# The delta-rule stage on 32x32 tiles: compact grams, an inverse by doubling, and a 128x32 scan with outputs issued within it

## The chip, the cores and the metric

The kernel runs on the 8 cores of one Trainium2 chip. Each core works through the whole network for its own sequence of 512 tokens (one of eight in the batch); the cores exchange nothing. The metric is the device time in microseconds of the slowest core.

## What is computed

The network is a chain of eight stages on a 512x128 activation. The first is a delta-rule attention with 4 heads of 32. In the reference, cut to what matters here (`q`, `k` normalised per head, `v` and `kb = k * beta` scaled by `beta`, everything cut into 16 chunks of 32 tokens):

```python
q = silu(_causal_dwconv(x @ Wq, conv_q)); k, v = ...   # 4 taps per channel
T = where(tri, 0.0, -(kb @ swapaxes(k, -1, -2)))
for i in range(1, chunk):
    T = T.at[..., i, :].add(einsum('...j,...jl->...l', T[..., i, :], T))
T = T + eye(chunk); u = T @ v; w = T @ kb
def step(S, xs):
    qi, ki, ui, wi = xs
    attn = where(fmask, 0.0, qi @ swapaxes(ki, -1, -2))
    u2 = ui - wi @ S
    oi = qi @ S + attn @ u2
    return (S + swapaxes(ki, -1, -2) @ u2, oi)
fs, fl = _fir(vh, fir_short), _fir(vh, fir_long)       # 3 and 31 taps
```

`T` is the inverse of a unit lower triangular 32x32 matrix per head and chunk, 64 of them. The scan over chunks is sequential in `S` (32x32 per head). `fs`, `fl` and the scan's output are then mixed by a small router. The other seven stages (attentions, feed-forward and expert layers) are not touched.

## The kernel before

The program is written engine by engine; the engines meet at semaphores. Each stage is a list of parts, and after each part every engine drains and waits for the other three (L603, L604), so parts never overlap. The delta stage has the parts norm, solve, scan and mix. SyncE loads everything in one written order (L615 to L629): what norm needs, then what solve, mix and the later stages need. Activations are kept with channels on the 128 partitions (4 heads of 32) and tokens along the free axis, 4 tiles of 128 tokens. A 32-bit matmul appears in the trace as two records, each with its own weight load; a transpose as one.

**solve** (PE L1251 to L1319, VectorE L1863 to L1902, ScalarE L2287 to L2330). Convolution taps are folded into the weights: VectorE multiplies `de_w` by the taps (L1985), and PE does 3 x 4 shifted matmuls of 512 columns plus one for beta. ScalarE applies Silu, squares q and k; PE sums over heads, the inverse root is found by a Newton step, spread and transposed back by PE; VectorE forms `k_T`, q, `vb_T` and `kb_T` (L1870 to L1875). PE transposes three of them to token order. Then, for two token tiles at a time (`tp`), 8 blocks of 128x128 (4 heads x 2 tiles) are worked: the gram and its transpose, both full 128x128 although only the four 32x32 blocks of the diagonal matter (masks of size 128x128 remove the rest), and the inverse by doubling in four levels, in two halves of four blocks. A level is

```python
m = mm(part(4 + x, k), gram_T[:, k, :], X[:, k, :])     # L1302
mm(part(2 * x, k), XT[:, k, :], Ym[:, k, :])            # L1308
m = mm(part(2 * x + 1, k), Ym[:, k, :], XT[:, k, :])    # L1310
```

with a mask between (L1895) and additions to `X` and `XT` after (L1901, L1902), all 128x512. Then u and w are formed. Beside this, ScalarE makes the 32 later products of the FIR filters (`product`, four buffers) and POOL adds each to its sum (L2443), one after another.

**scan** (PE L1321 to L1357, VectorE L1904 to L1918). The state is one 128x128 matrix, block diagonal by head. For each of 16 chunks PE multiplies w by the state, VectorE subtracts from u (L1914), PE adds k times u2 into PSUM, VectorE copies that through a mask back to the state (L1918). The product of state and q, the own scores and the own outputs are issued by PE between these, in the order of L1341 to L1355. ScalarE evacuates each tile's output. Before the first chunk VectorE clears the state (L1970) and PE its bank (L1420).

**mix** follows, and after it a part that prepares the later stages (`late_ready`).

## Time and profile before

| | |
|---|---|
| median of 3 runs | 947.19 us (946.91 to 948.2) |
| span of the profiled execution, slowest core | 946.5 us |
| spans of the 8 cores | 933.9 to 946.5 us |
| time of the profiled execution itself | not listed apart from its span |
| busy: PE, PE weight loads, VectorE, ScalarE, POOL | 87%, 47%, 48%, 34%, 10% |
| norm, solve, scan, mix of the delta stage | 0 to 16.5, to 120, to 163.5, to 206.4 us |

The span runs from the first to the last instruction of one core. Matmuls overlap each other, so a busy PE says little of how full it is; a record's mean duration holds latency that the next one hides, and the pitch of a group is its busy time over its count. The granted clock is TensorE's share of full speed. Source lines of PE are mostly L640, a helper, and those of ScalarE L2026.

### The profile page before, as it was taken

The page shows a single profiled execution, that of the slowest core. Times are in us where ns is not written, and L with a number is a line of the kernel's source. Part 1 is how long each engine was busy: PE and PEld are TensorE (multiplying, and loading weights), DVE is VectorE, ACT ScalarE, POOL GpSimd, SP SyncE. Part 2 cuts the span into 40 slices and gives each one's busy share as a digit, 9 for nine tenths or more (in the row PEclk, how much of TensorE's full clock was granted, in tenths as well). Part 3 has the DMA queues.
Part 4 walks back from the last instruction along what each step waited for, and adds up shares of the span by engine and source line. Part 5 has one row for each costly group of instructions (what it writes and reads, how often), then busy time and mean ns, then how long its engine had stood idle before and what let it go on. Part 6 is the DMA issues. An engine that isn't in the chain of part 4 may idle for free.

```text
span 946.5 us, 9896 instructions; the slowest of 8 cores (933.9 to 946.5 us)
## 1 busy us (share of the span) xinstructions
PE 826.9 (87%) x3779; PEld 442.8 (47%) x3779; DVE 457.6 (48%) x899; ACT 323.7 (34%) x488; POOL 96.6 (10%) x112
## 2 busy tenths in 40 slices
PE   5788888946999797998899978898999989789998
PEld 2477855422444333564344433475444445543443
DVE  1165522164786263663588354453343226944322
ACT  1353201300466312453346630443502235534121
POOL 0064600020100000100100000200100032100000
PEclk9777955776999898999999989999799987999999
DMA  7940000000000000000000000200000000000000
GB/s 179 267 138 2 1 1 1 0 0 1 0 1 1 1 0 1 1 1 1 0 1 1 1 1 0 90 1 1 1 0 1 0 1 1 1 1 1 0 1 11
DMA packets 10404, 16.79 MB, mean 18 GB/s; under 512 B 3890, under 2 KB 6964, under 8 KB 9844
## 3 DMA queue, kind: packets, MB, share of 16 engines
q1 hardware_dynamic: 10356, 16.16, 6.0%
q8 instruction: 30, 0.49, 0.2%
q14 instruction: 18, 0.15, 0.1%
HBM read 15.89 MB, written 0.26 MB: 17 GB/s over the span
## 4 chain that ended last, share of the span: by engine, by line
PE 63%; DVE 13%; issue 5%; ACT 4%; POOL 1%; POOLq 0%; ACTq 0%; DVEq 0%; PEldq 0%
PE banks L640 58%; DVE work L1588 5%; ACT work L2026 1%; ACT L2026 1%; PE banks L784 1%; POOL work L2401 1%; PE banks L675 1%; PE banks L744 1%; ACT sq L2026 1%; DVE hT L1466 1%; PE banks L790 0%; DVE delta L1918 0%; PE banks L660 0%; ACT km L2026 0%; POOLq L603 0%
## 5 line engine op out<-in xcount | busy, mean ns | idle before, releaser
L2026 ACT ACTIVATE work<-banks 128x512 f32<-128x512 f32 (+8 forms) x266 | 175.9, 679 | 281.0 <-PE banks L640 273.7
L640 PE MATMUL banks<-work,weights 128*128 128x512 f32 (+3 forms) x440 | 213.0, 612 | 7.3 <-DVE work L1798 2.3
L640 PE MATMUL banks<-delta 128*128 128x128 f32 (+7 forms) x700 | 120.7, 359 | 19.8 <-DVE delta L1918 5.9
L640 PEld LDWEIGHTS banks<-work,weights 128*128 128x128 f32 (+2 forms) x440 | 80.7, 193 | 105.6 <-issue 87.6
L1588 DVE TENSOR_REDUCE work<-banks 128x1 f32<-128x512 f32 (+3 forms) x192 | 113.3, 621 | 28.6 <-PE banks L640 27.4
L640 PEld LDWEIGHTS banks<-delta 128*128 128x128 f32 (+2 forms) x700 | 91.2, 223 | 48.3 <-issue 27.9
L640 PE MATMUL banks<-km,qs 128*128 128x512 f32 (+5 forms) x224 | 95.2, 451 | 7.9 <-DVE work L1588 2.7
L1856 DVE TENSOR_TENSOR work<-work,banks 128x512 f32<-128x512 f32 x64 | 44.0, 688 | 100.5 <-ACT work L2026 76.9
L640 PE MATMUL banks<-hT,weights 128*128 128x512 f32 x156 | 82.4, 638 | 2.0 <-ACT work L2026 1.2
L640 PE MATMUL banks<-qa,km 128*128 128x512 f32 (+5 forms) x256 | 72.0, 375 | 0.4
L640 PE MATMUL banks<-work 128*32 128x512 f32 (+8 forms) x778 | 66.9, 404 | 4.0 <-ACT work L2026 3.8
L640 PEld LDWEIGHTS banks<-km,qs 128*128 128x128 f32 x224 | 41.7, 191 | 52.0 <-DVE work L1588 34.8
L640 PE MATMUL banks<-zeros_b 128*128 128x512 bf16 (+1 forms) x247 | 61.4, 351 | 1.2 <-DVE delta L1970 1.2
L640 PEld LDWEIGHTS banks<-qa,km 128*128 128x128 f32 x256 | 43.7, 195 | 14.8 <-ACT work L2026 5.7
L640 PEld LDWEIGHTS banks<-hT,weights 128*128 128x128 f32 x156 | 30.6, 203 | 40.7 <-issue 34.4
L2026 ACT ACT_TABLE_LOAD x30 | 38.5, 1283 | 30.6 <-PE banks L640 20.1
L2443 POOL TENSOR_TENSOR delta<-delta 128x512 f32<-128x512 f32 x32 | 42.0, 1311 | 37.1 <-ACT delta L2026 32.5
L2428 POOL CAST km<-ks 32x512 fp32r<-32x512 f32 x32 | 19.5, 609 | 210.5 <-DVE ks L1581 109.8
L640 PEld LDWEIGHTS banks<-zeros_b 128*128 128x128 bf16 x247 | 24.6, 111 | 34.5 <-issue 25.1
L2026 ACT ACTIVATE delta<-banks 128x512 f32<-128x512 f32 (+3 forms) x20 | 9.6, 489 | 88.9 <-PE banks L640 80.8
L640 PE MATMUL banks<-xT,center 128*128 128x512 f32 x16 | 13.6, 943 | 29.5 <-POOLq L603 18.6
L2026 ACT ACTIVATE delta<-delta 128x512 f32<-128x512 f32 (+4 forms) x43 | 27.4, 661 | 24.4 <-POOL delta L2443 16.1
(259 smaller groups left out, 802.2 us busy)
## 6 DMA issues: line engine op xcount, KB each, us to landing
weights<-in_mo_gate SPq DMA_DIRECT2D x1, 2048.0 KB
weights<-in_mo_up SPq DMA_DIRECT2D x1, 2048.0 KB
weights<-in_mo_down SPq DMA_DIRECT2D x1, 2048.0 KB, 8.3
weights<-in_ff_w SPq DMA_DIRECT2D x1, 1024.0 KB
delta<-in_de_taps SPq DMA_DIRECT2D x1, 768.0 KB, 6.9
delta<-in_levels SPq DMA_DIRECT2D x1, 320.0 KB, 5.5
delta<-in_band_qk SPq DMA_DIRECT2D x1, 320.0 KB
delta<-in_band_kq SPq DMA_DIRECT2D x1, 320.0 KB
```

The costliest lines, as they stand in the source:

```text
L640: return pe.matmul(o, lhsT, rhs, start=start, stop=stop, skip_group_check=True)
L675: m = pe.transpose(mi[:, t * P:(t + 1) * P], ln_y[:, t:t + 1].broadcast_to([P, P]), ident[:, :])
L744: m = pe.transpose(mi[:, t * P:(t + 1) * P], mst[:, g % 2, t, :], ident[:, :])
L784: m = pe.transpose(mi[:, t * P:(t + 1) * P], cs[:, g % 2, t * P:(t + 1) * P], ident[:, :])
L1466: dve.tensor_tensor(h, hc[:, :], mi[:, :], ALU.mult).then_inc(sig["ln_done"], 1)
L1588: dve.tensor_reduce(mx[:, g % 2, n:n + 1], s1[:, i % 2, 0:e - a], AX.X, ALU.max)\
L1856: dve.tensor_tensor(act_m[:, u % 3, :], sg_early[:, u, :] if u < EARLY else sg[:, u % 2, :], six[2 * (u % 2) + 1], ALU.mult)\
L2026: return act.activation(o, i, fn, **k)
L2401: pool.tensor_tensor(by_head(pn[:, u % 2, :]), by_head(ex[:, n % 3, 0:L]), bc(den[:, u % 2, :], 2, BLK), ALU.mult)\
L2428: pool.tensor_copy(km[rows, g % 3, j, :], ks[rows, g, :].bitcast(F32)).then_inc(sig["km_pool"], 1)
L2443: pool.tensor_tensor(f3[:, n, :], f3[:, n, :], products[:, i % 4, :], ALU.add)\
```

## The change

The convolution is done as one projection each for q, k and v (`de_w` unscaled); ScalarE evacuates it times the last tap, and VectorE adds the three earlier taps from PSUM, shifted (nine operations). The grams of all 64 blocks are 32x32 matmuls, placed so that chunk-in-tile is on the partitions and tile, head and column lie along the free axis: 128x512 words hold all 64 (`gram_T`, `X`). The inverse is by doubling in the same four levels, for all 64 blocks together; the masked grams of the levels are made ahead (`gram_joins`, by VectorE and POOL). To multiply 64 blocks, one operand is spread into zeroed block-diagonal buffers (`spread_X`, `spread_Y`), half by VectorE and half by ScalarE. VectorE's 32x32 transpose turns X, u and k. In the scan the state is 128x32 (a head's rows on its 32 partitions), w and k are spread block-diagonally per chunk (`spread_w`, `spread_k`), every state is kept, and the outputs of chunk c - 5 are issued after chunk c's update as 32x32 matmuls; those of the last five chunks follow. The own scores are all made before the levels. The scan belongs to the solve part now, so that the barrier between them is gone. POOL starts the FIR additions after three of its `join` operations and masks the scores between the eighth and ninth addition. SyncE loads one 128x224 constant in place of the level, causal and head-block masks, and the taps unrepeated. The two filler counts of the solve go from (3, 5) to (2, 3).

The diff, cut to its core, the outer indentation of the functions taken off:

```diff
...
-    a["de_taps"] = np.stack([n(s + "conv_" + c).T for c in "qkv"]).reshape(1, -1).repeat(P, 0)
+    a["de_taps"] = np.concatenate([n(s + "conv_" + c) for c in "qkv"], 1)
...
-solve_loads = ["de_w", "de_wb", "head_sel", "level0_T", "levels", "de_fir"]
+solve_loads = ["de_w", "de_wb", "head_sel", "tri", "de_fir"]
...
-FILL_SOLVE, FILL_MIX, FILL_KEYS = (3, 5), (3, 10, 8, 5), 9
+FILL_SOLVE, FILL_MIX, FILL_KEYS = (2, 3), (3, 10, 8, 5), 9
...
+AHEAD, BESIDE, BEHIND = 4, 1, 5
+
+def join(engine, n):
+
+    return engine.tensor_tensor(gram_joins[:, n, :].rearrange("p (a k) -> p a k", k=CHUNK), gram_T.rearrange("p t h k -> p (t h) k"),
+                                bc(joins[n], 1, NC), ALU.mult)
...
-        for t in range(CONV):
-            m = mm(six[c], w_tap[:, c, t, :], hT[:, t:t + L], start=(t == 0), stop=(t == CONV - 1))
-        m.then_inc(sig["conv_ready"], 1)
-    mm(six[3], dw["de_wb"], h).then_inc(sig["conv_ready"], 1)
+        mm(banks[:, c, :], dw["de_w"][:, c * P:(c + 1) * P], h).then_inc(sig["conv_ready"], 1)
+    mm(banks[:, 3, :], dw["de_wb"], h).then_inc(sig["conv_ready"], 1)
...
+    pe.wait_ge(*due("beta_step", 1))
+    pe.wait_ge(*due("qk_done", 2))
+    def grams(held_in, left, right):
+        for t in range(NT):
+            for c in range(CHUNKS):
+                for n in range(DH):
+                    r, tok = rows_of(n), slice(t * P + c * CHUNK, t * P + (c + 1) * CHUNK)
+                    m = mm(banks[rows_of(c), held_in[n], t * CHUNK:(t + 1) * CHUNK], left[r, tok], right[r, tok])
+        m.then_inc(sig["gram_ready"], 1)
+    def own_scores():
+        for c in range(NC):
+            for n in range(DH):
+                r, tok = rows_of(n), slice(c * CHUNK, (c + 1) * CHUNK)
+                m = mm(banks[r, HEADS + n, tok], k_T[r, tok], q_T[r, tok])
+        m.then_inc(sig["at_ready"], 1)
+    def turn_X():
+        for t in range(NT):
+            m = pe.transpose(banks[:, TURN, t * P:(t + 1) * P], X[:, t, :, :].rearrange("p h k -> p (h k)"), ident[:, :])
+        m.then_inc(sig["xt_ready"], 1)
+    grams(range(HEADS, HEADS + DH), kb_T, k_T)
+    pe.wait_ge(*due("qk_done", 3))
+    grams(TURNED_GRAM, k_T, kb_T)
+    pe.wait_ge(*due("xa_ready", 1))
+    pe.wait_ge(*due("gram_done", 2))
+    turn_X()
     pe.wait_ge(*due("qk_done", 4))
+    for src, bank in ((kb_T, STATE_TERM), (vb_T, UPDATE)):
         for t in range(NT):
+            m = pe.transpose(banks[:, bank, t * P:(t + 1) * P], src[:, t * P:(t + 1) * P], ident[:, :])
         m.then_inc(sig["tok_ready"], 1)
+    own_scores()
+    for n in range(1, LEVELS + 1):
+        half = CHUNK // 2
+        pe.wait_ge(*due("xb_ready", 4 * n))
+        pe.wait_ge(*due("joined", n))
+        for t in range(NT):
+            for x in range(DH):
+                m = mm(banks[rows_of(x), PAIR, t * CHUNKS * half:(t + 1) * CHUNKS * half],
+                       gram_joins[:, n - 1, (t * DH + x) * CHUNK:(t * DH + x + 1) * CHUNK],
+                       upper(spread_X[:, t, x, :, :], n))
+        m.then_inc(sig["y_ready"], 1)
+        pe.wait_ge(*due("yb_ready", 4 * n))
+        pe.wait_ge(*due("xt_done", n))
+        if n == 1:
+            pe.wait_ge(*due("tok_done", 2))
+        for t in range(NT):
+            for c in range(CHUNKS):
+                m = mm(banks[rows_of(c), UPDATE, t * DH * half:(t + 1) * DH * half], XT[:, t, c, :],
+                       spread_Y[:, t, c, :, :].rearrange("p h k -> p (h k)"))
+        m.then_inc(sig["z_ready"], 1)
+        if n < LEVELS:
+            pe.wait_ge(*due("xa_ready", n + 1))
+            turn_X()
+    pe.wait_ge(*due("xb_ready", 4 * (LEVELS + 1)))
+    for src, bank in ((kb_tok, PAIR), (vb_tok, UPDATE)):
+        for t in range(NT):
+            for x in range(DH):
+                m = mm(banks[rows_of(x), bank, t * P:(t + 1) * P], src[:, t, rows_of(x)],
+                       spread_X[:, t, x, :, :].rearrange("p c k -> p (c k)"))
+        m.then_inc(sig["wu_ready"], 1)
+    def outputs(c):
+        tok = slice(c * CHUNK, (c + 1) * CHUNK)
+        if c:
+            for n in range(DH):
+                r = rows_of(n)
+                mm(banks[r, HEADS + n, tok], states[r, c, :], q_T[r, tok], start=False, stop=False)
+        for n in range(DH):
+            r = rows_of(n)
+            m = mm(banks[r, HEADS + n, tok], u2[r, c, :], within[r, c, :], start=(c == 0), stop=(c == NC - 1))
+        return m
...
+    for c in range(NC):
+        if c == 0:
+            pe.wait_ge(*due("ub_ready", 1))
+        else:
+            if c == 1:
+                pe.wait_ge(*due("wb_ready", 4))
+            pe.wait_ge(*due("S_ready", c))
+            at = (c % 2) * DK
+            mm(banks[:, STATE_TERM, at:at + DK], spread_w[:, c, :, :].rearrange("p h k -> p (h k)"), states[:, c, :])\
+                .then_inc(sig["ws_ready"], 1)
+            pe.wait_ge(*due("u2_ready", c))
+        if c < NC - 1:
+            mm(banks[:, TURN, 0:DK], spread_k[:, c, :, :].rearrange("p h k -> p (h k)"), u2[:, c, :], start=(c == 0),
+               stop=False).then_inc(sig["su_ready"], 1)
+        if c >= BEHIND:
+            if c == BEHIND:
+                pe.wait_ge(*due("at_masked", 1))
+            outputs(c - BEHIND)
+    for c in range(NC - BEHIND, NC):
+        m = outputs(c)
+    m.then_inc(sig["o_ready"], 1)
...
-    dve.wait_ge(*due("silu_ready", 4))
+    for c in range(3):
+        dve.wait_ge(*due("acc_ready", c + 1))
+        for back in range(1, CONV):
+            if back > 1:
+                dve.wait_ge(*due("conv_step", 3 * c + back - 1))
+            tap = CONV * c + CONV - 1 - back
+            dve.scalar_tensor_tensor(qkv_s[:, c, back:L], banks[:, c, 0:L - back], conv_w[:, tap:tap + 1],
+                                     qkv_s[:, c, back:L], ALU.mult, ALU.add).then_inc(sig["conv_step"], 1)
+    dve.wait_ge(*due("beta_raw", 1))
...
+    gram = banks[:, HEADS:HEADS + DH, 0:P].rearrange("p h (t k) -> p t h k", t=NT)
...
+    dve.wait_ge(*due("gram_ready", 1))
+    dve.tensor_tensor(X, gram, everywhere(below_diagonal), ALU.mult).then_inc(sig["x_step"], 1)
+    dve.wait_ge(*due("x_step", 1))
+    dve.tensor_tensor(tiles_X, tiles_X, bc(eye, 1, NC), ALU.add).then_inc(sig["xa_ready"], 1)
+    dve.wait_ge(*due("xa_ready", 1))
+    dve.wait_ge(*due("gram_done", 2))
+    join(dve, 0).then_inc(sig["joined"], 1)
...
+    for n in range(1, LEVELS + 1):
+        dve.wait_ge(*due("y_ready", n))
+        pair = banks[:, PAIR, 0:L // 2].rearrange("p (a k) -> p a k", a=NC)
+        for x in range(2):
+            r = rows_of(x)
+            dve.tensor_copy(spread_Y.rearrange("p t c h k -> p (t c) h k")[r, :, x, :], pair[r, :, :])                            .then_inc(sig["yb_ready"], 1)
+        spread_keys(n - 1)
+        dve.wait_ge(*due("z_ready", n))
+        update = packed(banks[:, UPDATE, 0:L // 2], n)
+        dve.tensor_tensor(upper(tiles_X, n), upper(tiles_X, n), update, ALU.add).then_inc(sig["xa_ready"], 1)
+        if n < LEVELS:
+            for c in range(2):
+                r = rows_of(c)
+                block = upper(blocks_X[r, :, c, :], n)
+                dve.tensor_tensor(block, block, update[r, :, :, :], ALU.add).then_inc(sig["xb_ready"], 1)
+    dve.wait_ge(*due("xa_ready", LEVELS + 1))
+    dve.transpose(turned_X, X.rearrange("p t h k -> p (t h k)")).then_inc(sig["turned"], 1)
...
+    dve.wait_ge(*due("wu_ready", 2))
+    dve.transpose(u2.rearrange("p c k -> p (c k)"), banks[:, UPDATE, :]).then_inc(sig["ub_ready"], 1)
+    for c in range(NC):
+        if c:
+            at = (c % 2) * DK
+            dve.wait_ge(*due("ws_ready", c))
+            if c == 1:
+                dve.wait_ge(*due("ub_ready", 1))
+            dve.tensor_tensor(u2[:, c, :], u2[:, c, :], banks[:, STATE_TERM, at:at + DK], ALU.subtract)\
+                .then_inc(sig["u2_ready"], 1)
+        if c < NC - 1:
+            dve.wait_ge(*due("su_ready", c + 1))
+            dve.tensor_copy(states[:, c + 1, :], banks[:, TURN, 0:DK]).then_inc(sig["S_ready"], 1)
...
+def first_products():
+    act.wait_ge(*due("values_ready", 1))
+    for n in range(2):
+        product(f3[:, n, :], n, 0).then_inc(sig["first_taps"], 1)
+def later_products(first, last):
+    for i in range(first, last):
         if i >= 4:
             act.wait_ge(*due("product_added", i - 3))
         product(products[:, i % 4, :], *LATER_TAPS[i]).then_inc(sig["product_ready"], 1)
 
 def solve(kind):
+    act.wait_ge(loaded_solve, n_solve)
     for c in range(3):
         act.wait_ge(*due("conv_ready", c + 1))
+        tap = CONV * c + CONV - 1
+        f(qkv_s[:, c, :], banks[:, c, :], ACT.Copy, scale=conv_w[:, tap:tap + 1]).then_inc(sig["acc_ready"], 1)
     act.wait_ge(*due("conv_ready", 4))
+    f(beta_t, banks[:, 3, :], ACT.Tanh, scale=0.5).then_inc(sig["beta_raw"], 1)
+    for c in range(2):
+        act.wait_ge(*due("conv_step", 3 * (c + 1)))
+        f(qkv_s[:, c, :], qkv_s[:, c, :], ACT.Silu).then_inc(sig["silu_ready"], 1)
     act.wait_ge(*due("silu_ready", 2))
     f(qk_sq, qkv_s[:, 0:2, :], ACT.Square).then_inc(sig["squared"], 1)
+    act.wait_ge(*due("conv_step", 9))
+    f(qkv_s[:, 2, :], qkv_s[:, 2, :], ACT.Silu).then_inc(sig["silu_ready"], 1)
     deviation(cx[:, 64:64 + 2 * NT * DH], 2 * NT * DH, 1e-6)
+    first_products()
+    later_products(0, AHEAD)
+    act.wait_ge(*due("gram_ready", 2))
+    for n in (0, 2):
+        held = TURNED_GRAM[n]
+        f(gram_T[:, :, n:n + 2, :], banks[:, held:held + 2, 0:P].rearrange("p h (t k) -> p t h k", t=NT), ACT.Copy)                        .then_inc(sig["gram_done"], 1)
+    act.wait_ge(*due("xa_ready", 1))
+    act.wait_ge(blocks_zero, 4)
...
+    take_turned(1)
+    tiles = lambda bank: banks[:, bank, :].rearrange("p (t n) -> p t n", t=NT)
     act.wait_ge(*due("tok_ready", 2))
+    f(kb_tok, tiles(STATE_TERM), ACT.Copy).then_inc(sig["tok_done"], 1)
+    f(vb_tok, tiles(UPDATE), ACT.Copy).then_inc(sig["tok_done"], 1)
+    for n in range(1, LEVELS + 1):
+        act.wait_ge(*due("y_ready", n))
+        pair = banks[:, PAIR, 0:L // 2].rearrange("p (a k) -> p a k", a=NC)
+        for x in range(2, DH):
+            r = rows_of(x)
+            f(spread_Y.rearrange("p t c h k -> p (t c) h k")[r, :, x, :], pair[r, :, :], ACT.Copy).then_inc(sig["yb_ready"], 1)
+        later_products(AHEAD + BESIDE * (n - 1), AHEAD + BESIDE * n)
+        if n < LEVELS:
+            act.wait_ge(*due("xa_ready", n + 1))
+            for c in range(2, CHUNKS):
+                r = rows_of(c)
+                f(upper(blocks_X[r, :, c, :], n), upper(tiles_X[r, :, :], n), ACT.Copy).then_inc(sig["xb_ready"], 1)
+            take_turned(n + 1)
...
+    act.wait_ge(*due("at_ready", 1))
+    for n in range(DH):
+        r = rows_of(n)
+        f(within[r, :, :].rearrange("p c k -> p (c k)"), banks[r, HEADS + n, :], ACT.Copy).then_inc(sig["at_done"], 1)
+    later_products(AHEAD + BESIDE * LEVELS, len(LATER_TAPS))
...
     pool.wait_ge(*due("silu_ready", 3))
+    pool.wait_ge(prepared, 1)
     pool.tensor_copy(v_all[:, FIRL - 1:], qkv_s[:, 2, :]).then_inc(sig["values_ready"], 1)
 
+    pool.wait_ge(*due("gram_done", 2))
+    for n in range(1, LEVELS):
+        pool.wait_ge(*due("joined", n))
+        join(pool, n).then_inc(sig["joined"], 1)
     pool.wait_ge(*due("first_taps", 2))
     for i, (n, k) in enumerate(LATER_TAPS):
+        if i == AHEAD + BESIDE * LEVELS:
+            pool.wait_ge(*due("at_done", 4))
+            pool.tensor_tensor(within, within, bc(causal_T, 1, NC), ALU.mult).then_inc(sig["at_masked"], 1)
...
+for zero in (spread_X, spread_Y, spread_w, spread_k):
+    pool.memset(zero, 0.0).then_inc(blocks_zero, 1)
...
```

## Rows read from the trace of the kernel before

**Rows 1.** Windows by stage: us, busy of each engine, clock, DMA share, GB/s.
```profile
16.60:39.60 23.00, 19.32 (x58) 9.63 (x58) 3.82 (x8) 6.19 (x8) 0.61 (x1) 0.92 0.89 250
39.60:120.20 80.60, 65.65 (x492) 62.14 (x492) 43.32 (x64) 28.85 (x45) 41.95 (x32) 0.79 0.24 68
120.20:163.50 43.30, 36.60 (x161) 22.01 (x161) 13.28 (x49) 1.11 (x4) 0.00 (x0) 0.51 0.00 1
163.50:206.40 42.90, 35.68 (x110) 16.00 (x110) 14.67 (x36) 12.02 (x18) 0.00 (x0) 0.78 0.00 0
```

**Rows 2.** Timeline of one chunk of the scan, three narrow windows: start, us, engine.
```profile
125.69 0.18 PEld L640 LDWEIGHTS banks<-delta 128*32 128x32 f32 x2 [0.72 <-DVE delta L1918]
...
126.25 1.06 PEld L640 LDWEIGHTS banks<-delta 128*128 128x128 f32 x4 [0.38 <-issue]
126.36 0.28 DVE L1914 TENSOR_TENSOR delta<-delta,banks 32x128 f32<-32x128 f32 x1 [0.73 <-PE banks L640]
...
127.65 0.29 DVE L1918 TENSOR_TENSOR delta<-banks,delta 128x128 f32<-128x128 f32 x1 [0.48 <-PE banks L640]
128.00 0.13 PEld L640 LDWEIGHTS banks<-delta 128*32 128x32 f32 x1 [0.68 <-DVE delta L1918]
...
126.25 0.50 PEld L640 LDWEIGHTS banks<-delta 128*128 128x128 f32 x2 [0.38 <-issue]
```

**Rows 3.** Timeline, start of the solve.
```profile
16.65 1.76 DVE L1985 TENSOR_TENSOR delta<-delta 128x1536 f32<-128x1536 f32 x1 [0.20 <-PEq L603]
...
20.45 0.34 PEld L640 LDWEIGHTS banks<-hT,delta 128*128 128x128 f32 x1 [0.52 <-issue]
...
24.37 0.19 PEld L640 LDWEIGHTS banks<-hT,delta 128*128 128x128 f32 x1 [0.24 <-issue]
...
32.36 1.05 ACT L2026 ACTIVATE delta<-delta 128x1024 f32<-128x1024 f32 x1
...
39.59 0.69 DVE L1870 TENSOR_TENSOR delta<-delta,banks 128x512 f32<-128x512 f32 x1 [2.06 <-PE banks L1270]
```

**Rows 4.** Groups by shape, VectorE and ScalarE: busy us, mean ns of one, idle.
```profile
L1747 DVE TENSOR_TENSOR work<-work,weights 128x256 f32<-128x256 f32 x4 | 1.7, 426 | 0.1
...
L1964 DVE SCALAR_TENSOR_TENSOR delta<-delta,banks 128x512 f32<-128x512 f32 x1 | 0.7, 747 | 1.2 <-PE banks L1402 1.2
...
L1925 DVE COPY delta<-banks 32x512 f32<-32x512 f32 x1 | 0.7, 679 | 2.0 <-PE banks L640 2.0
...
L1811 DVE TENSOR_TENSOR work<-banks,weights 128x32 f32<-128x32 f32 x2 | 0.4, 192 | 3.5 <-PE banks L640 3.5
...
L2026 ACT ACT_TABLE_LOAD x30 | 38.5, 1283 | 30.6 <-PE banks L640 20.1 <-DVE work L1811 8.9 <-DVE work L1492 1.1
...
L2026 ACT ACTIVATE delta<-banks 128x512 f32<-128x512 f32 x11 | 6.6, 597 | 20.1 <-PE banks L640 12.0 <-PE banks L1276 8.1
...
L2026 ACT ACTIVATE delta<-banks 128x256 f32<-128x256 f32 x4 | 1.3, 381 | 24.0 <-PE banks L640 24.0
```

**Rows 5.** Groups by shape, 80 to 87 us.
```profile
L640 PE MATMUL banks<-delta 32*128 32x128 f32 x32 | 4.2, 376 | 0.0
...
L640 PE MATMUL banks<-delta 128*128 128x32 f32 x16 | 2.0, 278 | 0.8 <-DVE delta L1902 0.8
...
L640 PE MATMUL banks<-delta 128*32 128x128 f32 x16 | 0.7, 278 | 0.0
```

**Rows 6.** Groups at 824.5 to 825.1 us, and a window of 50 ns.
```profile
L640 PE MATMUL banks<-work 128*32 128x64 f32 x16 | 0.6, 222 | 0.0
...
82.10:82.15 0.05, 0.05 (x8) 0.05 (x10) 0.00 (x0) 0.00 (x0) 0.00 (x0) 1.00 0.00 0
```

**Rows 7.** Timeline of POOL, filter additions.
```profile
101.68 9.78 POOL L2443 TENSOR_TENSOR delta<-delta 128x512 f32<-128x512 f32 x7 [0.48 <-POOL delta L2443]
```

**Rows 8.** DMA issues: KB each, us to landing.
```profile
center<-in_center SPq DMA_DIRECT2D x1, 64.0 KB, 2.9
...
ident<-in_ident SPq DMA_DIRECT2D x1, 64.0 KB, 5.3
```

More of the change, by code:

```diff
@@ L105, in shape_constants @@
     c["lower_rank"] = np.tile((np.arange(8)[None, :] < np.arange(8)[:, None]).reshape(1, 64), (P, 1))
-    lev = np.zeros((5, P, P))
-    for n in range(5):
-        s = 1 << n
-        same = i[:, None] // (2 * s) == i[None, :] // (2 * s)
-        lev[n] = -(same & (i[:, None] % (2 * s) >= s) & (i[None, :] % (2 * s) < s)).astype(np.float64)
-    c["level0_T"] = lev[0].T
-    c["levels"] = lev.transpose(1, 0, 2).reshape(P, -1)
-    c["chunk_causal_T"] = ((i[:, None] // CHUNK == i[None, :] // CHUNK) & (i[:, None] <= i[None, :])).astype(np.float64)
+    row, col = np.arange(P)[:, None] % CHUNK, np.arange(CHUNK)[None, :]
+    below = -((row % 2 == 1) & (col == row - 1)).astype(np.float64)
+    joins = [-((row >> n + 1 == col >> n + 1) & (row >> n & 1 == 0) & (col >> n & 1 == 1)).astype(np.float64) for n in range(1, 5)]
+    c["tri"] = np.concatenate([below, row == col, row <= col, *joins], 1)
     st = np.zeros((P, 3, 32))
@@ L341, in hybrid_network @@
         dw["de_wr1_stats"] = D.take(4 * P, rows=32)
-        w_tap = D.take(3, CONV, P)
+        conv_w = D.take(dram["de_taps"].shape[1])
         inv_tau = D.take(DH)
@@ L509, in hybrid_network @@
             if s == "delta":
-                parts += [(s, "solve")] + [(s, "scan")] + [(s, "mix")]
+                parts += [(s, "solve")] + [(s, "mix")]
                 late_from = len(parts)
@@ L1272, in solve @@
+                grams(range(HEADS, HEADS + DH), kb_T, k_T)
[4 more added lines that the diff above has]
+                turn_X()
                 pe.wait_ge(*due("qk_done", 4))
-                for n, (src, bank) in enumerate(((k_T, six[4]), (vb_T, six[5]), (kb_T, six[2]))):
+                for src, bank in ((kb_T, STATE_TERM), (vb_T, UPDATE)):
                     for t in range(NT):
-                        m = pe.transpose(bank[:, t * P:(t + 1) * P], src[:, t * P:(t + 1) * P], ident[:, :])
+                        m = pe.transpose(banks[:, bank, t * P:(t + 1) * P], src[:, t * P:(t + 1) * P], ident[:, :])
@@ L1428, in masks_zeroed @@
                     pe.wait_ge(zeroed, 2)
-            run_parts(pe, dict(before_attend=masks_zeroed, before_solve=taps_ready, before_mix=mix_weights_ready, norm=norm, attend=attend, route=route, moe=moe, solve=solve, scan=scan, mix=mix,
-                                          before_scan=clear_state, late=late_ready))
+            run_parts(pe, dict(before_attend=masks_zeroed, before_solve=solve_ready, before_mix=mix_weights_ready, norm=norm, attend=attend, route=route,
+                               moe=moe, solve=solve, mix=mix, late=late_ready))
         @block.vector
@@ L2018, in late_ready @@
                 dve.sem_inc(prepared, 1)
-            run_parts(dve, dict(norm=norm, attend=attend, route=route, moe=moe, solve=solve, scan=scan, mix=mix,
-                                           before_scan=zero_state, before_solve=join_taps, before_mix=mix_constants, late=late_ready))
+            run_parts(dve, dict(norm=norm, attend=attend, route=route, moe=moe, solve=solve, mix=mix,
+                                before_solve=solve_ready, before_mix=mix_constants, late=late_ready))
         @block.scalar
@@ new lines, in solve @@
+                act.wait_ge(*due("turned", 1))
+                for c in range(2, CHUNKS):
+                    r = rows_of(c)
+                    f(blocks_X[r, :, c, :], turned_X[r, :].rearrange("p (a k) -> p a k", a=NC), ACT.Copy).then_inc(sig["xb_ready"], 1)
+                act.wait_ge(*due("wu_ready", 1))
+                for x in range(2, DH):
+                    r = rows_of(x)
+                    f(spread_w[r, :, x, :], banks[r, PAIR, :].rearrange("p (a k) -> p a k", a=NC), ACT.Copy).then_inc(sig["wb_ready"], 1)
@@ L2364, in late_ready @@
                 act.wait_ge(loaded_late, n_late)
-                act.wait_ge(prepared, 4)
+                act.wait_ge(prepared, 3)
                 act.wait_ge(zeroed_km, 3)
-            run_parts(act, dict(norm=norm, attend=attend, route=route, moe=moe, solve=solve, scan=scan, mix=mix,
+            run_parts(act, dict(norm=norm, attend=attend, route=route, moe=moe, solve=solve, mix=mix,
                                            before_mix=mix_constants, late=late_ready))
```

295 lines of the change are left out of this document (89 added, 206 removed).

## The prediction

> **What bounds the kernel now.** The windows by stage come first [rows 1]. The delta stage's solve and scan lie between 16.6 and 163.5 us. The scan's 43.3 us run at a granted clock of 0.51 with VectorE busy 13 us and PE 37 us: neither is full, so it is a chain. Its timeline shows the chain [rows 2]: w's product on PE, a subtraction on VectorE (L1914), the update on PE, a masked copy (L1918), next chunk. Sixteen chunks in 43.3 us are 2.7 us each, the shortest 2.31 (125.69 to 128.00). PE's other work (scores, outputs, L1325 to L1339) stands in PE's queue inside that chain. In the solve's 80.6 us PE is busy 66 and its weight loads 62: there PE itself is the bound, on 128x128 gram tiles whose contents are 32x32 blocks. Everything after 206.4 us is left alone, and parts are separated by barriers (L603), so what the solve and scan lose is lost from the span. The sum goes against this execution: its span is 946.5, the median 947.19, and no separate time of the execution is given; I carry the 0.7 us between them.
>
> **Start of the solve** [rows 3, 4]. Removed: the tap product (L1985, 1.76) and PE's wait for it, and 9 of 13 convolution matmuls. PE starts at 16.6 instead of 18.6. A 512-column matmul took two records of 0.86 us at first (a load and the gap behind it, 0.34 + 0.52) and 0.43 later. At the slow price the three projections end at 18.3, 20.0 and 21.7 and beta's at 23.4. VectorE's nine tap additions cost 0.75 + 0.03 each = 7.0 and run from 19.2 to 26.2; the half for q and k is done at 23.9, so ScalarE decides: table 1.28, Tanh 0.60, two Silu 1.3, the square 1.05 from 23.6, done at 28.0, where it was 33.4. From the square's end to the first use of its inverse root (L1870) it took 6.2 us (33.4 to 39.6), and none of that is edited: norm sums, square root, three Newton steps, spreading, transposes. k_T starts at 34.2 instead of 39.6. If the clock rises in the middle of the four matmuls, 1.5 us more is won.
>
> **Small matmuls.** The change sends 64 + 64 + 64 matmuls of 32x32 (two gram orders, own scores), 192 in all, 384 records. No row has this shape. Bounds per record: column tiles of 32 with 128 columns, 16 records in 0.7 us, and with 64 columns 0.64 us, both less 0.2 to 0.3 of latency of the last, so 28 ns [rows 5, 6]; within 50 ns eight are in flight on four tiles [rows 6], and if half of them are new in it that is 13 ns each. The other end is row tiles, 32 records in 4.2 us, 131 ns [rows 5]. I take 28, the nearest in shape (separate column tiles, loads hidden); ends 13 and 131. The gram group then costs 3.6 us where the old 128-column grams of half the tokens took 4.2 [rows 5]; at 131 ns it would be 16.8. The Trainium skill (TensorEngine Tiling (Array Packing), Instruction Overhead) gives every matmul about 60 cycles. By its figure, as an estimate, a record costs 50 ns at 1.2 GHz, and the sum would be some 20 us higher than mine, near case C below. The rows at 28 ns were taken at the full clock, and no row shows the half clock for this shape.
>
> **Grams to the first level.** k_T and kb_T are 1.4, PE starts at 35.6; 128 records 3.6 + 0.3 latency = 39.4; X masked and joined with the identity on VectorE, 2 x 0.7 (hidden under the second gram). Second gram done at 43.1, two 256-column copies on ScalarE 0.8 [rows 4]: 43.9. Then on PE, in order: 4 turning transposes 0.9, 8 token transposes 1.7 (128 columns where 512 took 0.86, so 0.21 each at the half clock), two changes of tile shape 0.6, own scores 3.6, latency: level one starts at 50.5. Beside it, hidden: join 0 and spreading X (VectorE 2.1, ScalarE 1.2 + 1.8 of copies) and POOL's three joins (4.3, to 48.3).
>
> **Levels.** Each: y, 32 records of 64 columns, 0.9 + 0.3; spreading it, two 256-column copies on each engine, 0.85; z 1.2; then VectorE adds to X and two blocks, 3 x 0.43. That is 4.6, the last 3.7 without blocks: 17.4 for four, to 67.9. Hidden beside z: the key transposes (0.7) and one filter product on ScalarE (0.72). If z came faster, the product would delay ScalarE's blocks. The tiles are added in place, and a waiting ScalarE holds back its next product but nothing else. The final 32x32 transpose of X on VectorE is not in any row; I price it as a 512-column operation (0.7; half as much if it streams like a copy from SBUF, twice if it passes over the data twice), and four such lie on the path or near it. Spreading the turned X is 1.4. So 70.0. w's product, 32 records of 128 columns at the half clock on four column tiles (0.21 / 4 each), takes 1.7 + 0.3: 72.0. u's product follows and ends at 73.7.
>
> **Two chains then run to the end.** (1) POOL's filter additions. They now begin only after gram_done and the joins, and only 8 of 32 are placed ahead of the mask. ScalarE copies w (1.2) and the four score banks (2.4), at_done is 75.7; the mask at the price of an addition 1.4; then 24 additions. Seven took 9.78 [rows 7], which is six pitches of 1.42 and a last addition of 1.27; ScalarE's product (0.72) fits in a pitch and runs up to three ahead, so POOL sets the rate. 24 x 1.42 = 34.1: **111.2**. Before, this chain lay wholly under the solve's PE work and cost nothing; its cover now is the scan. (2) The scan. w's two copies (0.68 each) are done before u's product; the 128x512 transpose on VectorE then ends at 74.4. A step: PE 0.67 to the subtraction (125.69 to 126.36), VectorE 0.19 for 32 columns where it had 0.28, handoff 0.06, twice: 1.85. From chunk 5 the outputs follow su in PE's queue, ahead of the next wait for S_ready: the two loads of 126.25 take 0.50, four take 1.06, so the next shape began 0.57 after the first; then 16 records 0.45, then back 0.33. Su to next w becomes 1.35 instead of 0.93: a step of 2.28. 0.9 + 4 x 1.85 + 10 x 2.28 + 4.3 for the last chunk and the six outputs behind (96 records 2.7, the rest latency) = 35.4, to 109.8, then two evacuations 1.35: 111.2. The two ends meet; 111.5 with the barrier, where mix began at 163.5. So 52.0 saved.
>
> **Edits priced at nothing.** Zeroing 7168 words a partition on POOL is hidden at the start, where POOL has nothing else to do in 16.6 us of loads and norm; it would have to take longer than those to show. Clearing the state (L1970, L1420) goes with the barrier before the scan, inside the 52. SP: 1.2 MB less is loaded ahead of the late weights, which nothing waits for. But ident, the last of the four that norm needs, took 5.3 us to land where center took 2.9 [rows 8], with the taps (1536 words a partition, 768 KB) queued behind; I give 0.5 for it (0 to 2.4). Sum: 947.2 - 52.0 - 0.5 = **894.7**.
>
> **Rivals.** (A) The scan outlasts POOL: if a change of shape or the outputs cost what the old step cost, 2.7 a chunk, the scan takes 43.3, ends at 119 and the time is 902. For it: PE's queue order; against: the outputs are a quarter of the old columns. (B) Small records at 13 ns and the clock up by the grams: 384 x 15 ns = 5.8 and 1.5, so 887; POOL's chain starts earlier by as much. (C) A feed limit on PE's queue: nothing in the trace holds PE at one record per 28 ns for more than 32 records, and a gram asks for 128. Priced at 62 ns a record, the mean of 13 and 112 (whole-array records, 16 in 2.0 us less latency [rows 5]). 34 ns more on 384 + 256 records is 22, on the scan's 256 another 8.7: 925. For it: late weights are still being loaded during the grams, and instructions come from memory too. The Trainium skill (TensorE: Matmul & The Clock Gate, Back-to-back issue gap) has 62 ns per matmul for decoding without hardware; by that rule it would be this case, and the 28 ns rows speak against it. (D) Slower: row tiles serialise, in grams, scores and outputs, since four row tiles ran little faster than one after another. At 131 ns the some 930 records on the path cost 103 ns more each, 96 us: 990. It turns the sign from 28 + 57 = 85 ns. Against: there the loads were 128 columns wide.
>
> **Chances.** Forecast 0.52, A 0.22, B 0.12, C 0.10, D 0.04. The range takes the forecast, A, B's near part and its own clock and pricing errors: 881 to 914. About 0.2% (1.9 us) is what a measurement can tell: faster 0.96, same 0.01, slower 0.03.
>
> **What would show it.** Right: k_T's product near 34; gram groups near 3.6 us; level pitch 4.6; POOL's last addition and the output copies within 2 us of each other near 111; the mix stage unchanged at 43. Wrong: gram groups of 8 us or more (C, D), VectorE's state copies over 2.5 us apart (A), POOL idle before the scan ends, or idle PE inside the gram groups.

## The result, and the profile after

| | before | after |
|---|---|---|
| median, us | 947.43 (946.91 to 948.2) | 905.63 (902.58 to 906.81) |
| ratio, 95% interval | | 0.9552 (0.9533 to 0.9571) |
| span of the profiled execution, slowest core | 946.5 | 903.7 (its time 905.47) |
| start of mix, median of the eight cores (range) | 162.6 (160.5 to 163.5) | 115.1 (114.5 to 116.1) |
| from there to the end of the span, median (range) | 776.3 (770.6 to 783.1) | 783.9 (772.4 to 789.0) |

The changed kernel is 41.8 us faster, and the forecast of 894.7 was 10.9 us too low. Start of mix is the first matmul of the mix part on PE. The chip was disturbed in most runs of the second group of experiments, so its kernels are read only up to the start of mix, and not by their times.

Windows by stage of the kernel after, core 5, the slowest; columns as in [rows 1]:

```profile
14.94:32.61 17.67, 11.79 (x37) 7.24 (x37) 8.51 (x15) 13.20 (x18) 0.61 (x1) 0.71 0.96 254
32.61:78.68 46.07, 23.78 (x728) 19.21 (x728) 19.77 (x37) 17.90 (x35) 13.47 (x11) 0.50 0.44 141
78.68:114.72 36.04, 22.73 (x308) 18.69 (x308) 7.05 (x32) 20.50 (x30) 31.41 (x25) 0.52 0.00 1
114.72:157.62 42.90, 39.33 (x101) 18.38 (x102) 12.06 (x30) 10.73 (x17) 0.00 (x0) 0.62 0.00 0
```

From the first use of the inverse root to the end of the solve took 80.6 us with PE busy in 65.7 of them [rows 1]; it now takes 46.1 and PE is busy for only 23.8. That is a surprise: PE was the bound, and the forecast still had it busy. In the third row POOL is busy 31.4 of 36.0 us. The last row covers the 42.9 us that were the whole mix before; at a clock of 0.62 (0.78 before) mix isn't done in them, and ends at 163.1.

Ahead of `k_T` PE sums q and k over the heads, with matmuls that the change doesn't touch (before, then after; the granted clock there is 1.00 before and 0.50 now, on every core):

```profile
33.46 1.95 PE L640 MATMUL banks<-delta 128*128 128x4 f32 x16 [0.98 <-ACT delta L2026]
...
24.86 3.57 PE L658 MATMUL banks<-delta 128*128 128x4 f32 x16 [4.95 <-ACT delta L2070]
```

Timeline, from `k_T` to the first level, PE, VectorE and POOL (after, core 5; `...` marks lines left out):

```profile
32.61 0.69 DVE L1905 TENSOR_TENSOR delta<-delta,banks 128x512 f32<-128x512 f32 x1 [2.06 <-PE banks L1285]
...
34.17 1.86 PE L658 MATMUL banks<-delta 32*32 32x32 f32 x160 [1.60 <-DVE delta L1907]
...
40.63 1.20 PE L658 MATMUL banks<-delta 32*32 32x32 f32 x96 [4.61 <-issue]
...
42.68 1.09 PE L1309 MATMUL banks<-ident,delta 128*128 128x128 f32 x4 [0.84 <-ACT delta L2070]
...
43.48 3.53 POOL L538 TENSOR_TENSOR delta<-delta 128x512 f32<-128x512 f32 x3 [17.41 <-DVE delta L538]
43.56 1.92 PE L1321 MATMUL banks<-ident,delta 128*128 128x128 f32 x8
...
45.41 0.53 PE L658 MATMUL banks<-delta 32*32 32x32 f32 x20
...
48.27 2.48 PE L658 MATMUL banks<-delta 32*32 32x32 f32 x127 [2.34 <-issue]
54.62 0.65 PE L658 MATMUL banks<-delta 128*32 128x64 f32 x13 [3.87 <-issue]
```

160 records of 32x32 run in 1.86 us, 11.6 ns each, at the half clock. Then PE stands still three times for "issue", 4.61 + 2.34 + 3.87 = 10.8 us. No engine ends these waits: `k_T` and `kb_T` were ready. Between stops PE does 96 + 4 + 8 + 20 = 128 records, and then 128 again (127 shown); the last 19 shown of these are already the first level's y product, which began at 49.91, so the third stop falls inside it. The DMA view, cut into short windows, has a packet of another queue before each restart (columns: packets, MB, share of 16 engines; the windows are 38.3 to 39.4, 39.4 to 45.2 and 45.2 to 47.2 us):

```profile
q1 hardware_dynamic: 350, 0.27, 88.7%
q8 instruction: 1, 0.02, 5.1%
...
q1 hardware_dynamic: 369, 1.96, 106.1%
...
q1 hardware_dynamic: 48, 0.57, 96.5%
q8 instruction: 1, 0.02, 5.5%
```

One instruction packet (16 KB) in 38.3 to 39.4, PE restarts at 40.63; one in 45.2 to 47.2, PE restarts at 48.27; the third in 52.1 to 53.2, restart at 54.62. So 128 matmul records with their 128 weight loads come per packet. All eight cores have the three stops, together 10.3 to 12.0 us. Meanwhile the loads' queue takes nearly all of the engines: the late weights.

Levels, the turned X, and w's product:

```profile
58.90 1.08 PE L658 MATMUL banks<-delta 128*32 128x64 f32 x32
...
63.64 1.08 PE L658 MATMUL banks<-delta 128*32 128x64 f32 x32
...
72.04 0.71 DVE L1945 STREAM_TRANSPOSE delta<-delta 128x512 f32<-128x512 f32 x1
...
74.14 3.64 PE L658 MATMUL banks<-delta 128*32 128x128 f32 x64 [2.63 <-ACT delta L2070]
```

The pitch of a level (from one y or z product to the same one of the next level) is 4.74 us, and from PE's restart at 54.62 to the end of the four it is 17.4. The scan, two consecutive steps, and its end:

```profile
87.19 1.55 PE L658 MATMUL banks<-delta 128*128 128x32 f32 x12 [0.28 <-DVE delta L1964]
87.86 0.19 DVE L1968 COPY delta<-banks 128x32 f32<-128x32 f32 x1 [0.72 <-PE banks L658]
...
88.78 0.19 DVE L1964 TENSOR_TENSOR delta<-delta,banks 128x32 f32<-128x32 f32 x1 [0.73 <-PE banks L658]
...
89.03 1.57 PE L658 MATMUL banks<-delta 128*128 128x32 f32 x20 [0.28 <-DVE delta L1964]
...
89.70 0.19 DVE L1968 COPY delta<-banks 128x32 f32<-128x32 f32 x1 [0.72 <-PE banks L658]
...
100.68 13.93 POOL L2527 TENSOR_TENSOR delta<-delta 128x512 f32<-128x512 f32 x10
...
105.67 1.50 PE L658 MATMUL banks<-delta 32*32 32x32 f32 x96 [0.28 <-DVE delta L1964]
...
107.24 1.39 DVE L1972 COPY delta<-banks 32x512 f32<-32x512 f32 x2 [1.63 <-PE banks L658]
...
114.73 2.07 PE L658 MATMUL banks<-delta 128*128 128x512 f32 x2 [7.56 <-POOLq L621]
```

State copies are 1.84 us apart (87.86 to 89.70), where a chunk took 2.7 on average (16 in the 43.3 us of [rows 1]). The group of PE at 89.03 holds the update, a chunk's outputs and the next w product, x20, and the copy that follows isn't later for it. PE is done at 107.17, the output copies on VectorE at 108.6 and on ScalarE at 111.0; POOL adds until 114.61 (ten additions in 13.93, the pitch of 1.41 as in [rows 7]), and PE waited 7.56 us for it. The last output copy ends 3.6 us before POOL.

### The profile page after: what moved, and what is told of

Read it like the earlier page. It is cut to its first block, busy times and chain, and to the rows that moved or that the text cites. A ratio compares the mean times of both kernels' runs of the same rounds, so it can differ in the third digit from the quotient of the medians.

```text
span 903.7 us, 10586 instructions; the slowest of 8 cores (886.9 to 903.7 us)
## 1 busy us (share of the span) xinstructions
PE 771.3 (85%) x4141; PEld 397.8 (44%) x4141; DVE 432.3 (48%) x862; ACT 338.0 (37%) x511; POOL 105.7 (12%) x120
## 4 chain that ended last, share of the span: by engine, by line
PE 67%; DVE 14%; issue 8%; ACT 5%; POOL 4%; POOLq 1%; DMA 0%; ACTq 0%; SPq 0%; DVEq 0%; PEldq 0%
PE banks L658 61%; DVE work L1614 5%; POOL delta L2527 3%; ACT L2070 2%; ACT work L2070 2%; PE banks L693 1%; ACT delta L2070 1%; PE banks L802 1%; POOL work L2477 1%; DVE hT L1492 1%; ACT sq L2070 1%; PE banks L762 1%; POOLq L621 1%; PE banks L808 1%; PE banks L1309 0%
## 5 line engine op out<-in xcount | busy, mean ns | idle before, releaser
L658 PE MATMUL banks<-delta 32*32 32x32 f32 (+7 forms) x1072 | 67.4, 297 | 38.9 <-issue 10.8
L658 PEld LDWEIGHTS banks<-delta 32*32 32x32 f32 (+2 forms) x1072 | 46.1, 166 | 59.7 <-issue 26.8
L658 PE MATMUL banks<-work 128*32 128x512 f32 (+8 forms) x778 | 66.8, 404 | 4.0 <-ACT work L2070 3.8
L2070 ACT ACTIVATE delta<-delta 128x512 f32<-128x512 f32 (+6 forms) x56 | 34.3, 635 | 30.5 <-POOL delta L2527 13.0
L658 PEld LDWEIGHTS banks<-work 128*32 128x32 f32 (+2 forms) x778 | 20.1, 116 | 25.7 <-ACT work L2070 12.0
```

Of the source, the lines that this page charges most:

```text
L658: return pe.matmul(o, lhsT, rhs, start=start, stop=stop, skip_group_check=True)
L2070: return act.activation(o, i, fn, **k)
```

## The experiments

From the traces two theories came. **P**: POOL's additions alone set the end of the solve, from the mask on. **F**: between 34 and 55 us PE waits for its own instructions, which stand behind the late weights (the loads for later stages) in the DMA engines. All starts of mix below are medians of the eight cores.

**The changed kernel again**, with the kernels of the same group.

> The changed kernel once more, as the base of this group. Both theories: about 905 us (902 to 907). In the profile three stalls of PE with no releaser but issue, of 2 to 5 us each, in the grams and own scores, and PE idle some 7 us before the mix stage while POOL ends its additions.

907.04 us (0.9573, 0.9554 to 0.9592), start of mix 115.9; the three stops are there on every core, and so is PE's wait for POOL. Its profiled execution takes 53.5 to 56.2 us from the start of mix to the next norm where the first profile had 55.1 to 61.7, at the same code.

**POOL's additions ahead of its joins.**

```diff
-        AHEAD, BESIDE, BEHIND = 4, 1, 5
+        AHEAD, BESIDE, BEHIND = 8, 2, 5
...
-                pool.wait_ge(*due("gram_done", 2))
-                for n in range(1, LEVELS):
-                    pool.wait_ge(*due("joined", n))
-                    join(pool, n).then_inc(sig["joined"], 1)
...
+                    if i == AHEAD:
+                        pool.wait_ge(*due("gram_done", 2))
+                        for m in range(1, LEVELS):
...
```

> POOL adds eight products before its joins and sixteen before the mask instead of none and eight (AHEAD 8, BESIDE 2, joins placed at addition AHEAD); no other work changes. Theory 1 (POOL's chain of 24 additions at 1.41 us after the mask ends the solve, 7.4 us behind the scan's PE work): 16 additions are left, 22.7 us, the chain ends some 11 us earlier and the scan with its evacuations becomes the end, so 5 to 6 us are saved: about 899.5. Rival (the end of the solve is set by PE's scan, POOL's last additions are beside it): no change, 905.

899.94 us (0.949, 0.9471 to 0.9508), start of mix 111.2, 4.7 earlier, although the first state copy came 0.9 later (81.2 after 80.3). On core 0 POOL ends at 106.1 and PE's outputs last:

```profile
109.04 1.50 PE L658 MATMUL banks<-delta 32*32 32x32 f32 x96 [0.28 <-DVE delta L1964]
110.61 1.20 ACT L2070 ACTIVATE delta<-banks 32x512 f32<-32x512 f32 x2 [9.43 <-PE banks L658]
...
112.11 1.22 PE L658 MATMUL banks<-delta 128*128 128x512 f32 x1 [1.57 <-DVEq L621]
```

PE now waits 1.57 us, for VectorE. P holds; the scan became the end after 4.7 us.

**The late weights held back** until the own scores are issued.

```diff
+            sp.wait_ge(*due("at_ready", 1))
             for k in LATE_CONSTS:
```

> SyncE holds the loads for the later stages back until the own scores are done (a wait on at_ready before the late constants). Theory 1 (the three PE stalls, 10.8 us together, are PE waiting for its next instructions, whose fetch stands behind the weight loads on the DMA engines): the stalls shrink to under 1 us each and the gram section shortens by 8 to 10 us, the end by as much: about 896. Rival (the stalls are PE's own, for instance from many small tiles or a fetch that is slow by itself): stalls unchanged, time unchanged at 905, or later if the weights then arrive late for the second stage.

893.81 us (0.9422, 0.94 to 0.9445), start of mix 104.9, 11.0 earlier. Core 5:

```profile
33.80 1.85 PE L659 MATMUL banks<-delta 32*32 32x32 f32 x160 [1.60 <-DVE delta L1908]
37.37 1.21 PE L659 MATMUL banks<-delta 32*32 32x32 f32 x96 [1.71 <-issue]
...
42.14 1.99 PE L659 MATMUL banks<-delta 32*32 32x32 f32 x147
45.02 0.45 PE L659 MATMUL banks<-delta 128*32 128x64 f32 x13 [0.89 <-issue]
```

The stops of 4.61, 2.34 and 3.87 became 1.71, none and 0.89. By the median of the cores they sum to 2.5 us where the changed kernel again had 11.7, which is 9.2 of the 11.0. Some of the rest is that PE also runs faster between stops: 147 records in 1.99 us where 20 and 127 took 0.53 and 2.48. F holds. From the start of mix on it took 777.8 by the median, against 778.6 of the changed kernel again, so the later loads cost nothing there.

**Both.**

> Both edits, additions first and late loads held back. If both theories hold the savings add: 905 - 5.5 - 9 = about 890. If the additions ahead of the joins delay the joins once the grams come earlier, 2 to 4 us of it are lost again.

890.61 us (0.937, 0.9312 to 0.9429), start of mix 99.0, 16.9 earlier where the two edits alone gave 4.7 and 11.0: the savings add, as expected. Its executions lie between 881.5 and 895.2, a wide spread for a base. POOL ends 4.9 to 6.1 us before mix on each core, so this is the base on which the terms of the scan show.

**Outputs all behind the scan** (16 chunks behind instead of 5), on that base.

> Base: the version with POOL's additions started earlier and the late weight loads held back (890.6 us, 0.937 of before), where TensorE and not POOL ends the solve. Edit: all 16 chunks' outputs are issued behind the last chunk of the scan instead of five chunks behind within it. Theory (outputs within the scan fall wholly into the wait for VectorE's copy, at no cost to the step, as the trace of the changed kernel shows with 1.84 us a step with and without them): scan step stays at 1.84 at the half clock, the trailing group grows from five chunks' outputs to sixteen, about 11 more chunks of 16 records at 12 ns plus their shape changes, so +2 to +4 us at mix: 893 to 895. Rival (my prediction's term: each chunk's outputs cost the step 0.43 us, 11 of them 4.7 us): the steps get shorter by 4.7 us and the tail longer by 2 to 4, so 888 to 890.

> The version with all outputs behind the scan once more, on another chip or at another time, for its whole time. Theory: its steps are 0.02 us shorter (1.83 against 1.85) and its tail from the last copy of a state to the start of mix 7.2 us against 4.3, so start of mix 1.5 to 2.5 us later than the base's 97.6 to 100.0, and 892.5 us. Rival (my prediction's term of 0.43 us a chunk): 888 to 890.

In the second group: start of mix 100.9. Again, in the third group: 101.4, 886.68 us (0.9358, 0.934 to 0.9375). State copies are 1.83 us apart against 1.85 with outputs within. From the last state copy to mix it is 7.2 us against 4.2. Steps, tail and both starts favour the theory; the time of 886.7 is below both expectations, and against the base of another group it says nothing (the intervals overlap). The outputs in a row, with a stop within them (third group, core 2):

```profile
94.48 2.03 PE L659 MATMUL banks<-delta 32*32 32x32 f32 x134 [0.28 <-DVE delta L1966]
97.56 1.75 PE L659 MATMUL banks<-delta 32*32 32x32 f32 x114 [1.04 <-issue]
```

**Matmuls of zeros in the scan**, one of 256 columns behind each of the two products of a step.

```diff
+                        stay_warm(banks[:, UPDATE, :], 256)
                         pe.wait_ge(*due("u2_ready", c))
...
+                    stay_warm(banks[:, UPDATE, :], 256)
                     if c >= BEHIND:
```

> Same base. Edit: one 256-column bf16 matmul of zeros after each of the two chained matmuls of every chunk of the scan, while VectorE works. Theory (the scan step is 1.84 us at the half clock level and 1.48 us at the full one, so TensorE's clock sets a fifth of it; and the mix stage takes 53 to 56 us on cores where it starts at a high clock, 60 to 62 where not): the granted clock of the stretch of the scan rises to the full level, start of mix 5 us earlier, mix stage 53 to 56 us on all cores, together 880 to 884. Rival (the clock stays at the half level and the fills only stand ahead of the chained matmuls): each fill takes 0.21 us and the wait of VectorE leaves 0.28, so steps 1.84 to 2.2, 890 to 896.

Start of mix 100.2. Steps 2.06 us on every core, and the granted clock of the scan stays at 0.50 to 0.53 (70 to 98 us, all cores). The rival holds, with the price that it named, 0.21. The row of VectorE shows it: the subtraction waits 0.95 for PE where it waited 0.73. The theory also spoke of the mix stage, which isn't read in this group.

```profile
80.06 0.63 PE L659 MATMUL banks<-delta 128*128 128x32 f32 x2
...
80.51 0.40 PE L659 MATMUL banks<-zeros_b 128*128 128x256 bf16 x1
...
81.88 0.19 DVE L1967 TENSOR_TENSOR delta<-delta,banks 128x32 f32<-128x32 f32 x1 [0.95 <-PE banks L659]
```

**The same, and two such matmuls behind y and z of levels two to four.**

> As the version with the filled scan, and besides two 256-column bf16 matmuls of zeros behind the y and the z records of levels two to four, where TensorE waits some 1 us each time. Theory (the small fp32 records hold the clock at the half level through the levels, and busier gaps raise it): level pitch 4.74 falls to 4.2 or less and the clock of 52 to 66 us rises; 3 us below the filled scan, 877 to 881. Rival (clock unchanged, the fills of 0.42 us a pair lie in waits): equal to the filled scan within 1 us. Second rival: fills stretch past the waits, up to +2 us.

Start of mix 99.1, and the first state copy at 66.8 where the filled scan alone had 68.1. Between 52 and 58 us core 5 has a clock of 1.00 (0.65 without), and its levels are 4.02, 3.98 and 3.90 us apart. The theory holds for the levels, with 1.2 of the 3 us that it asked for.

**First gram's products issued twice**, 128 records more.

```diff
+                                for _ in range(2 if left is kb_T else 1):
+                                    m = mm(banks[rows_of(c), held_in[n], ...
```

> Same base. Edit: each of the 64 first gram products is issued twice in a row (the second overwrites the first with the same numbers), 128 more records. Theory (a 32x32 record costs 11.6 ns, and the remaining 'issue' stall of 1.8 us after 160 records is a fixed wait for one fetch of instructions): start of mix +1.5 us, 892. Rival (the engine runs such records faster than its instructions arrive, so the stalls grow with their number): the stalls after the first 160 records grow by 1.5 to 4 us besides, start of mix +3 to +6, 894 to 897.

Start of mix 101.8, 2.8 later than the base, which ran in another group. Within its own group the first state copy came at 71.7, against 68.1 of the filled scan and 68.3 of the outputs behind the scan, which are the base up to there: 3.4 to 3.6 later. Core 1, PE alone:

```profile
33.31 2.30 PE L659 MATMUL banks<-delta 32*32 32x32 f32 x160 [1.60 <-DVE delta L1909]
37.07 1.80 PE L659 MATMUL banks<-delta 32*32 32x32 f32 x128 [1.46 <-issue]
40.53 1.21 PE L659 MATMUL banks<-delta 32*32 32x32 f32 x96 [1.66 <-issue]
```

128 more records brought one more stop, exactly 128 records behind the first. The restarts are 3.46 us apart with no other traffic (under the loads they were 7.6 and 6.4), so a packet gives 27 ns a record, and the engine uses 12 to 14. The theory's fixed wait with 1.5 us for the records is too little, and the stop of the base is not a single fixed one. The rival has the mechanism but too high a price: the stops together grew by 1.3 us by the median (2.0 to 3.3) where it asked for 1.5 to 4, and the start of mix lies just under its 3 to 6, the first state copy at its lower edge.

**Outputs two chunks behind**, and **the same with the level fills but none in the scan**.

> Base: the version with POOL's additions started earlier and the late weight loads held back (890.6 us). Edit: outputs two chunks behind the scan instead of five. Theory (outputs within the scan cost its step 0.02 us, as 1.85 against 1.83 us with none in it, and the masked products are there 1 to 2 us after the scan begins): the trailing group shrinks from 96 records in 1.50 us to about 40 in 0.6, so start of mix 0.9 earlier, 889.5, steps unchanged at 1.85. Rival (the wait for the masked products now stands in the chain of the scan and holds its third chunk): the third step grows by 1 us or more and the gain is gone, 890 to 892.

> As outputs two chunks behind, and two 256-column bf16 matmuls of zeros behind the y and z records of levels two to four, none in the scan. Theory (the fills kept the granted clock at the full level through 52 to 58 us and took the level pitch from 4.7 to 4.0 us there, while the fills in the scan only cost 0.21 us a step): first copy of a state 1.4 us or more earlier, start of mix 2 to 2.5 us before the base, 888. Rival (the clock of that stretch follows what the cores do before it and not the fills): start of mix as with outputs two behind alone.

Two behind: 883.68 us (0.9319, 0.9303 to 0.9335), start of mix 98.5. From the last state copy to mix it is 3.6 us against 4.2, so 0.6 of the 0.9 expected; no step is over 1.89 us, so the mask of POOL holds nothing. With the fills: 881.66 us (0.9311, 0.9289 to 0.9333), start of mix 96.8, the best. In one group, outputs two behind beat outputs behind the scan by 3.0 us, the start of mix moving by 2.9. All three kernels of this group came out some 6 us under the times expected from the base's 890.6; why isn't shown, and one execution of the base took 881.5.

The gain of the fills in the whole time, 2.0 us, is within the intervals. The start of mix came 1.7 earlier and the first state copy 2.0. The clock between 52 and 58 us, by which the theory was put, doesn't decide it: it is 0.93 to 1.00 on five of eight cores with the fills and at most 0.78 in the base, but the kernel with the grams twice, which has no fills, has 0.98 to 1.00 there on three cores. The interval from the third level's addition to the fourth's does. Core 0, without fills and with them (columns as in [rows 1]):

```profile
56.02:60.75 4.73, 3.21 (x68) 2.40 (x68) 2.69 (x6) 3.60 (x8) 2.54 (x3) 0.50 0.90 226
...
54.38:58.27 3.89, 2.62 (x74) 1.64 (x72) 2.69 (x6) 3.60 (x8) 2.55 (x3) 1.00 0.95 218
```

With fills this interval takes 3.9 us or less on five cores here and on all eight in the earlier kernel with level fills; on the 80 cores of the ten profiles without level fills it is never under 4.25, and the clock never over 0.73. Without fills the clock rises in the first interval on some cores and falls back; the fills hold it. Two cores here got only part of it (4.17 and 4.18 us) and one nothing (4.73), and why isn't shown.

## Why the prediction was right and where it was wrong

By its own steps, on the slowest core:

- **Start of the solve.** Forecast 16.1 with its 0.5 for ident; measured 14.94. PE's first matmul waited for ident as before, and ran at 5.63 instead of 7.47. The bound of 2.4 held, the value taken was 1.3 too small. From there `k_T` was forecast 17.6 later and came 17.67 later, and that agreement is luck. The clock rose within the four projections (the case that it had named, at 1.5), so they were done 4.5 us after the start instead of 6.8, ScalarE's chain began 2.6 earlier than counted, and the second table that it loads took back 1.3. Then the step taken over as unedited at 6.2 us took 7.75: the sums over the heads ran at the half clock, 3.57 us for 1.95.
- **Small matmuls: the failed step.** The record was priced at 28 ns at any clock; it ran in 11.6. From `k_T` to PE's restart at 54.62, with the gram groups, the turns, the own scores and 19 records of the first y product in it, it takes 11.2 us without the stops, where 16.3 was forecast to the first level (its terms add to 50.7, or 51.0 with a latency, and not to the 50.5 that it wrote). But the stops came: 10.8 us. That is the sign of being wrong that it listed, idle PE inside the gram groups. Rival C named a limit on PE's feed and even its reason, loads and instructions from one memory, yet priced it as 34 ns on every record. It comes instead as one stop for each 128 records in a burst, longer under the bulk loads. Net +5.7 us: a price 5.1 too high and a wait of 10.8 put at nothing partly cancel.
- **Levels, turn, w.** Forecast 17.4 for the levels, 2.1 for turning and spreading, and 5.7 from w's product to `at_done`; measured 17.42, 2.10 and 5.7. The first is partly luck: the pitch is 4.74 for the 4.6 forecast, and the count begins with most of the first y product done. The 128x512 transpose on VectorE, priced 0.7 with no row for it, took 0.71.
- **POOL's chain.** The mask took 1.04 (to the next addition) instead of 1.4, and the 24 additions 33.66 for 34.1.
- **Scan: a term mis-sized.** 0.43 us a chunk were priced for outputs and changes of shape; they cost 0.02 (1.85 against 1.83 with none). PE's queue order puts them before the next wait, but they fit in the 0.93 us in which VectorE and its handoff are waited for. So the scan took 28.5 us for 35.4. Of the 6.9 between, 4.3 are this term, and 1.6 the last chunk with the outputs behind it (2.7 from the last state copy, for 4.3). The two ends didn't meet: PE was done 7.5 us ahead of POOL, the output copies 3.6, where it wanted both ends within 2. With the 1.57 us that the end takes behind PE's last output once POOL is out of the way, POOL alone cost about 6.0, as an estimate (7.56 - 1.57); the first experiment gained 4.7. The time didn't feel this error, since POOL covered it; it shows once POOL's chain is moved.
- **The rest of the span: a term put at no change.** From the start of mix the slowest core took 789.0 instead of 783.0. The code there is the same. From the start of mix to the next norm it took 61.7 us instead of 56.1, with the clock at 0.62 over the first 42.9 of them instead of 0.78, and the mix part alone 48.4 where the prediction wanted it unchanged at 43. What follows took 727.3 after 726.9. The 5.6 us vary with the execution: the same kernel profiled again took at most 56.2. By the medians of the cores the two parts are 58.3 after 56.1 and 724.3 after 720.7; but the cores of the one profile before range from 717.0 to 726.9 in the second, so that it moved for good isn't shown.
- **The 10.9 us.** Start of mix 114.7 instead of 111.0: 3.7 (starts -1.2, PE's feed +5.7, POOL -0.8). Rest of the span 6.0. Around the span 1.8 instead of 0.7: 1.1. The median over the profiled execution: 0.2 (rounding takes off 0.1).

No rival came to pass as written. A wanted steps of over 2.5 us, B had the record but not the clock (0.50 in the grams), C had the feed but as a price on every record, D wanted 131 ns.

## What to carry to other kernels

When a change replaces a few large instructions by hundreds of small ones in one burst, count the instructions as bytes: here each 128 matmul records (64 matmuls of 32 bits) with their weight loads wait for a 16 KB packet, 3.5 us apart when the DMA engines are free and 5.3 to 9.3 when weights stream (all cores of the changed kernel), and moving the weight loads behind the burst was worth 11 us for one line. Ask of each engine that a shorter chain uncovers, as POOL here, what it could do earlier. And price what is queued in a wait by the wait, not by its own length.

## What was not expected of the hardware

- A 32-bit 32x32 matmul record costs 11.6 ns in a stream at a granted clock of 0.50, its weight load hidden (14 ns in the kernel with the grams twice, 1.80 us for 128). The Trainium skill (TensorEngine Tiling (Array Packing), Instruction Overhead) gives about 60 cycles, which at this level is 50 ns, as an estimate. The measurement decides. An overhead of each tile that overlaps over 16 tiles would fit it, which is a guess and was not tried.
- The instruction stops: 128 records per packet, and a restart 1.1 to 1.6 us behind its landing.
- VectorE's 32x32-block transpose runs at the rate of a copy, 0.71 us for 128x512 and 0.70 for 32x512, where a 128x512 copy on VectorE took 0.69.
- Fills raised the granted clock in the levels, between bursts of y and z, and didn't in the scan, where they stood between single products. The first saved up to 0.8 us a level where they held the clock (4.73 to 3.9), the second cost 0.21 us a step.
